# Shared expert's 176 inner columns: blocks of 128 and 48 with a joint gate-and-up product, in place of two blocks of 88

## The chip, the cores and the metric

The kernel runs on one core of a Trainium2 chip. The metric is the device time of one execution in microseconds (us), lower is better; the median of several runs is quoted. All arithmetic that matters here is in float32.

## The reference

Two layers are applied to 32 tiles of 128 tokens with 128 features. Each layer adds a cross-attention with an MLP, and then a mixture of experts. The part that changes is the *shared expert* of the first layer's mixture, which every token passes, beside the 8 of 64 routed experts that a token is sent to:

```
def _mlp(x, gw, uw, dw):
    return jax.nn.silu(x @ gw.T) * (x @ uw.T) @ dw.T
...
routed = jnp.einsum('eth,te->th', expert_out, rw)
shared = _mlp(x, Sg, Su, Sd)          # Sg, Su: 176 x 128, Sd: 128 x 176
out = (routed + shared).reshape(B, S, H)
```

`x` is the normalised input; the result is scaled by tanh of a gate and added to the residual `X`. A routed expert has 88 inner columns, the shared one 176.

## The kernel before

The 32 tiles go in two chunks (`c` = 0, 1) of 16 tiles, and a chunk in groups of 4 tiles (512 tokens), so that a product has 512 moving columns. Every engine (PE for products, ACT for activations and evacuations, DVE for element-wise work, POOL for indirect DMAs, SP for plain DMAs) has a program of its own, written out by hand; semaphores tie them together. In order of time the stages are attention of chunk 0, `ffn(0)` (MLP, then the router's logits and the choice of experts), attention of chunk 1, `ffn(1)`, `experts(0)`, `experts(1)`, and a stream of layer-2 work to the end.

POOL sends the rows of a chunk to their experts' slots with 128 indirect DMAs (`scatter(c)`, line 964: 16 tiles by 8 experts); a chunk's `experts(c)` loads slots (SP, line 862), and stores results (SP, line 866). SP waits for the whole of `scatter(c)` before the first load of `experts(c)` (line 859). `scatter(1)` runs while `experts(0)` runs; it starts when DVE has written the row numbers (line 1657).

The shared expert's eight groups `g` are computed in two places.

*Groups 0 to 3 in `ffn(0)`.* `shared_up(g)` on PE makes four products (gate and up of block 0 into banks 1 and 2, lines 1921 and 1922, then of block 1 into banks 3 and 4). ACT's `shared_out(g)` turns each gate into a silu (line 1105) and copies each up product to SBUF (line 1106). DVE's `shared_h(g)` multiplies them (line 1452), PE's `shared_down(g)` makes eight products of 128 columns, two to a tile (line 1933), and DVE's `shared_x(g)` adds the result to `X` (line 1456). Groups 2 and 3 are placed inside the start of chunk 1's attention: PE's `between()` runs the logits (line 1913), `shared_up(2)`, `shared_down(1)`, `shared_up(3)` and the ranks, and only then the query product of the attention (line 1799), which waits for ACT's inputs (lines 1008, 1010). On ACT these stand behind `shared_out(3)` and the ranks' evacuation (line 1071).

*Groups 4 to 7 in `experts(0)`.* The loop over slots has one step `k` per 4 slots: PE makes hT (line 2002), T (line 1985), then raises `e_a`; the experts' gate and up (line 1993) and down products (line 2012), then raises `e_b`. ACT evacuates T (line 1142) and hT (line 1154) after `e_a` and makes the silu (line 1148) after `e_b`; DVE scales the output (line 1696) and multiplies (line 1683) after `e_b`. From step `SHARED` = 20 on, a group's work is laid out over five steps through the single bank 7, each piece at the head of PE's step: j = 0 gate, 1 up, 2 gate, 3 up (line 2026), 4 down (line 2030). At j = 0 and 2 ACT makes a silu out of the bank (line 1161); at j = 1 and 3 DVE multiplies it with the bank (line 1725); at j = 4 DVE adds to `X` (line 1727). So each evacuation has the rest of its step, and the next piece waits for it at the head of the next step:

```
elif j < 4:
    pe.wait_ge(r_si if j % 2 else r_h, 2 * g + (j + 1) // 2)
else:
    pe.wait_ge(r_h, 2 * g + 2)
```

Of the kernel before, what the change touches and what calls it, by code (L numbers as in the profile page):

```python
# [31 lines left out]
ALU = mybir.AluOpType  # L32
ACT = mybir.ActivationFunctionType
AX_X = mybir.AxisListType.X

P = 128
D = 128
# [4 lines left out]
E, NG, EI = 64, 8, 88  # L42
# [7 lines left out]
GC = TC // G  # L50
# [10 lines left out]
V_BQ, V_BK, V_GATES, V_END = 25, 26, 27, 31  # L61

R_LN1G, R_LN1B, R_BO, R_B2, R_BV, R_GBIAS, R_GB1, R_END = 0, 128, 256, 384, 512, 640, 704, 720

C_ID, C_UP, C_STEP, C_SLOT, C_HOT = 0, 128, 256, 272, 274

# [29 lines left out]
def build(nc, a):  # L96
    one = lambda i: bass.ds(i, 1)
    ctx = ExitStack()
    with ctx:
        def sb(name, shape, dt=F32):  # L100
            return ctx.enter_context(nc.sbuf_tensor("sb_" + name, shape, dt))

        def sem(name):
# [16 lines left out]
        A1 = sb("A1", [P, 7 * 1024])  # L120
# [5 lines left out]
        CON = sb("CON", [P, C_HOT])  # L126
        TG = sb("TG", [P, 4])
        GWT = sb("GWT", [P, E])
        SGW = sb("SGW", [P, 4, EI])
        SDW = sb("SDW", [EI, 2, D])  # L130
        UPB = sb("UPB", [P, P], BF16)
        ONB = sb("ONB", [P, P], BF16)
        SELB = sb("SELB", [P, TC, E], BF16)
# [4 lines left out]
        ZT = sb("ZT", [P, G * D])  # L138
# [12 lines left out]
        PS = ctx.enter_context(nc.psum_tensor("PS", [P, 8, 512], F32))  # L151
# [10 lines left out]
        XT = A1[:, 2048:2560]  # L162
        TMP = A1[:, 2560:3072]
        XT4 = [Yf[:, 512 * g:512 * (g + 1)] for g in range(B // G)]
        SIL = A1[0:EI, 2560:3072]
        SHH = [ZT[0:EI, :], A1[0:EI, 6656:7168]]
        SIL2, SHH2 = ([A1[0:EI, i + 2048 * u:i + 1024 + 2048 * u].rearrange("p (c n) -> p c n", c=2) for u in range(2)]
                      for i in (3072, 4096))

        RS, RC, RA, RB, RK = (RT5[:, 1024 * i:1024 * (i + 1)] for i in range(5))  # L170
# [50 lines left out]
        ld_c, ld_w, ld_m, ld_r, ld_wgu, ld_wd, ld_l = (sem(n) for n in (  # L221
            "ld_const", "ld_attn", "ld_mlp", "ld_route", "ld_wgu", "ld_wd", "ld_layer2"))
# [12 lines left out]
        r_z, r_t, r_te, r_l, r_gu, r_si, r_h, r_o, r_x = (sem("rt_" + n) for n in (  # L235
            "z", "zT", "zT_out", "logit", "gu", "silu", "h", "o", "x"))
# [23 lines left out]
        def bank(n, k=1, p0=0, p1=P):  # L260
            return PS[p0:p1, n:n + k, :].rearrange("p a n -> p (a n)")
# [2 lines left out]

        hT_bank = PS[0:EI, 5, :].rearrange("p (t n) -> p t n", t=G)

        def shared_step(c, k):
            n = k - SHARED
            return (n // 5 + GC, n % 5) if c == 0 and 0 <= n < 5 * GC else None

        def a_sig(c, k):
            return c * SIG + k + 3
# [529 lines left out]
        def _(sp):  # L802
# [15 lines left out]
            sp.dma_start(W1[:], a["w1"]).then_inc(ld_m, 16)  # L818
            sp.dma_start(W2[:], a["w2"]).then_inc(ld_m, 16)
            sp.dma_start(GWT[:], a["gwT"]).then_inc(ld_r, 16)  # L820
            sp.dma_start(SGW[:, :, :], a["sgu"]).then_inc(ld_r, 16)
            sp.dma_start(SDW[:, :, :], a["sd"]).then_inc(ld_r, 16)
            sp.wait_ge(cbf, 1)

# [170 lines left out]
        def _(act):  # L995
# [81 lines left out]
            def ffn(c):  # L1077
                lo = c * GC

                def z_out(g):  # L1080
                    act.wait_ge(m_t, g + 1)
                    nc.scalar.activation(XT, bank(0), ACT.Identity, bias=VEC[:, V_LN2B:V_LN2B + 1],
                                         scale=VEC[:, V_LN2G:V_LN2G + 1]).then_inc(m_te, 1)

                def gelu(g, part=range(4)):
                    for n in part:
                        act.wait_ge(m_h, g * 4 + (n + 1))
                        nc.scalar.activation(HT[:, n, :], bank(1 + n), ACT.Gelu,
                                             bias=VEC[:, V_B1 + n:V_B1 + n + 1]).then_inc(m_he, 1)

                def rows_out(i):
                    act.wait_ge(r_t, lo + i + 1)
                    nc.scalar.activation(XT4[lo + i], bank(ZBANK[i % 2]), ACT.Copy).then_inc(r_te, 1)

                def scores(h):
                    act.wait_ge(r_l, 2 * c + h + 1)
                    nc.scalar.activation(RS[:, 512 * h:512 * (h + 1)], bank(6), ACT.Sigmoid).then_inc(t_s, 1)

                def shared_out(g):
                    if g >= 2:  # L1100
                        act.wait_ge(r_h, 2 * g - 2)
                        act.wait_ge(r_o, g - 1)
                    for n in range(2):
                        act.wait_ge(r_gu, 2 * g + n + 1)
                        nc.scalar.activation(SIL2[g % 2][:, n, :], bank(1 + 2 * n, 1, 0, EI), ACT.Silu)
                        nc.scalar.activation(SHH2[g % 2][:, n, :], bank(2 + 2 * n, 1, 0, EI), ACT.Copy).then_inc(r_si, 1)

                for i in range(GC - 1):
                    z_out(lo + i)
                    gelu(lo + i)  # L1110
                z_out(lo + GC - 1)
                rows_out(0)
                rows_out(1)
                gelu(lo + GC - 1, range(0, 2))
                scores(0)
                gelu(lo + GC - 1, range(2, 4))
                if c == 0:
                    shared_out(0)
                    shared_out(1)
                rows_out(2)  # L1120
                rows_out(3)
                scores(1)
                if c == 0:
                    shared_out(2)
                    shared_out(3)
                ranks_out(c, 0)
                if c == 0:
                    attention(c + 1, True)
                total_out(c, 0, 6)
                if c == 0:  # L1130
                    ranks_out(c, 1)

            def experts(c):
# [21 lines left out]
                                         ACT.Copy).then_inc(e_hte, 1)  # L1155

                def shared(k, g, j):
                    if j % 2 == 0 and j < 4:
                        act.wait_ge(e_a, a_sig(c, k))
                        act.wait_ge(r_h, 2 * g + j // 2)  # L1160
                        nc.scalar.activation(SIL, bank(7, 1, 0, EI), ACT.Silu).then_inc(r_si, 1)

                for k in range(-2, SS + 1):
                    if k + 2 < SS:
# [24 lines left out]
        def _(dve):  # L1189
# [257 lines left out]

            def shared_h(g):
                h = SHH2[g % 2]
                for n in range(2):  # L1450
                    dve.wait_ge(r_si, 2 * g + n + 1)
                    v.tensor_tensor(h[:, n, :], SIL2[g % 2][:, n, :], h[:, n, :], ALU.mult).then_inc(r_h, 1)

            def shared_x(g):
                dve.wait_ge(r_o, g + 1)
# [218 lines left out]
            def experts(c):  # L1674
# [45 lines left out]
                    start = (c - 1) * TC  # L1720
                def shared(k, g, j):
                    dve.wait_ge(e_a, a_sig(c, k))
                    if j % 2:
                        dve.wait_ge(r_si, 2 * g + j // 2 + 1)
                        v.tensor_tensor(SHH[j // 2], SIL, bank(7, 1, 0, EI), ALU.mult).then_inc(r_h, 1)
                    if j == 4:
                        v.scalar_tensor_tensor(X[:, tiles(g), :], t3(bank(7)), TG[:, 1:2], X[:, tiles(g), :], ALU.mult,
                                               ALU.add).then_inc(r_x, 1)

# [34 lines left out]
        def _(pe):  # L1764
# [113 lines left out]
            def ffn(c):  # L1878
# [36 lines left out]
                    ins.then_inc(r_l, 1)  # L1915

                def shared_up(g):
                    for n in range(2):
                        if g:
                            pe.wait_ge(r_si, 2 * g + n - 1)  # L1920
                        mm(bank(1 + 2 * n, 1, 0, EI), SGW[:, 2 * n, :], XT4[g], start=True, stop=True)
                        mm(bank(2 + 2 * n, 1, 0, EI), SGW[:, 2 * n + 1, :], XT4[g], start=True,
                           stop=True).then_inc(r_gu, 1)

                def shared_down(g):
                    pe.wait_ge(r_h, 2 * g + 2)
                    if g:
                        pe.wait_ge(r_x, g)
                    else:
                        pe.wait_ge(m_x, GC + 1)  # L1930
                    for t in range(G):
                        for n in range(2):
                            ins = mm(PS[:, 5, t * D:(t + 1) * D], SHH2[g % 2][:, n, t * P:(t + 1) * P], SDW[:, n, :],
                                     start=(n == 0), stop=(n == 1))
                    ins.then_inc(r_o, 1)

                T(lo)
# [38 lines left out]
            def experts(c):  # L1976
# [39 lines left out]
                def shared(g, j):  # L2016
                    if j == 0:
                        pe.wait_ge(r_x, g)
                        if g == GC:
                            pe.wait_ge(t_rout, NRK + 4)  # L2020
                    elif j < 4:
                        pe.wait_ge(r_si if j % 2 else r_h, 2 * g + (j + 1) // 2)
                    else:
                        pe.wait_ge(r_h, 2 * g + 2)
                    if j < 4:
                        mm(bank(7, 1, 0, EI), SGW[:, j, :], XT4[g], start=True, stop=True)
                    else:
                        for t in range(G):
                            for n in range(2):
                                mm(PS[:, 7, t * D:(t + 1) * D], SHH[n][:, t * P:(t + 1) * P], SDW[:, n, :],  # L2030
                                   start=(n == 0), stop=(n == 1))

                experts_of = {}
# [100 lines left out]
```

## Time and profile before

| | us |
|---|---|
| median of 3 runs | 1180.41 |
| lowest and highest of them | 1175.01, 1181.0 |
| span of the profiled execution, first to last instruction | 1179.7 |
| PE busy in it | 1072.7 (91%) |
| DVE, ACT, POOL busy | 848.0, 630.7, 509.3 |

The whole time of the profiled execution is not listed apart from its span; the span is 0.7 us under the median, so that little lies around it. Busy shares are averages over stages with different limits. A line number is a line of the kernel. In a row of the timeline the first two numbers are start and duration in us, a bracket is the idle time before it and what ended it. A float32 product of 512 columns shows as two matmul instructions.

### The profile page before, as it was taken

Reading aid. Unit: us, or ns where it says so; the run is one execution under the profiler, and the core shown is the slowest. Engines: PE = TensorE matmul, PEld = TensorE weight load, DVE = VectorE, ACT = ScalarE, POOL = GpSimd, SP = SyncE. Lnnn points to the kernel's source line nnn. Section 1 sums busy time; section 2 is a strip of 40 time slices with the busy share of each in tenths; the row PEclk is TensorE's granted clock in tenths of the full one; section 3 lists DMA queues with packets and bytes.
Section 4 is the critical chain, followed back from the end, with each engine's and each line's share of the span. In section 5 each row is a group of like instructions: output and inputs, shape, how many; then the busy total and the mean of one; then the engine's idle time right before and its main releaser. Section 6 shows DMA issues by size and latency. Waiting matters only on the chain.

```text
span 1179.7 us, 20216 instructions
## 1 busy us (share of the span) xinstructions
PE 1072.7 (91%) x6233; PEld 748.6 (63%) x6233; DVE 848.0 (72%) x2842; ACT 630.7 (53%) x1078; POOL 509.3 (43%) x520
## 2 busy tenths in 40 slices
PE   4999998875899998969999969899899999999998
PEld 2556665653566665669988959889784445444443
DVE  4988887777798886687854526678574888888643
ACT  2555664523556664435544425445336667776775
POOL 0000000000677776016777777777525777771000
PEclk9999999978899999979999979899888999999999
DMA  9999200000111113226666756566544543554331
GB/s 272 315 284 326 87 1 1 1 1 1 38 50 52 52 52 88 56 81 217 220 188 213 225 176 211 176 198 191 162 149 166 198 156 123 183 205 162 121 151 53
DMA packets 104414, 165.21 MB, mean 140 GB/s; under 512 B 13423, under 2 KB 63063, under 8 KB 99673
## 3 DMA queue, kind: packets, MB, share of 16 engines
q1 hardware_dynamic: 87806, 130.39, 33.7%
q0 software_dynamic: 16512, 33.59, 9.7%
q8 instruction: 54, 0.88, 0.3%
q14 instruction: 42, 0.34, 0.1%
HBM read 94.46 MB, written 69.47 MB: 139 GB/s over the span
## 4 chain that ended last, share of the span: by engine, by line
PE 70%; DVE 21%; issue 4%; ACT 4%; DMA 1%; SPq 0%; DVEq 0%; ACTq 0%
PE PS L1993 9%; PE PS L2012 7%; PE PS L728 6%; PE PS L718 6%; PE PS L1837 5%; PE PS L1827 4%; PE PS L1804 4%; PE PS L1820 4%; PE PS L1799 4%; PE PS L1985 3%; PE PS L2002 3%; PE PS L1812 2%; PE PS L1897 2%; DVE sb_A L551 2%; PE PS L1890 2%
## 5 line engine op out<-in xcount | busy, mean ns | idle before, releaser
L964 POOL DMA_INDIRECT sorted_rows<-sb_XR,sb_POS x256 | 250.4, 978 | 438.4 <-PE PS L1812 299.8
L983 POOL DMA_INDIRECT sb_Y<-sorted_out,sb_POS x256 | 256.4, 1002 | 117.5 <-issue 67.8
L1993 PE MATMUL PS<-sb_WGU,sb_A 128*128 x768 | 137.6, 324 | 0.0
L728 PE MATMUL PS<-sb_A,sb_RT 128*128 128x512 f32 x256 | 131.8, 599 | 3.6 <-DVE sb_A L551 3.4
L1696 DVE TENSOR_TENSOR sb_A<-PS,sb_A 128x512 f32<-128x512 f32 x96 | 66.3, 690 | 94.8 <-PE PS L2012 94.3
L551 DVE SCALAR_TENSOR_TENSOR sb_A<-sb_A,sb_RW 128x512 f32<-128x512 f32 x124 | 84.9, 689 | 62.2 <-ACT sb_A L400 61.5
L1993 PEld LDWEIGHTS PS<-sb_WGU,sb_A 128*128 128x128 f32 x768 | 121.6, 198 | 0.0
L718 PE MATMUL PS<-sb_WGU,sb_RT 128*128 128x512 f32 x224 | 115.7, 598 | 0.0
L2012 PE MATMUL PS<-sb_RW,sb_A 88*128 x768 | 106.3, 283 | 9.1 <-DVE sb_A L1696 8.9
L394 ACT ACTIVATE sb_A<-PS,sb_A 128x512 f32<-128x512 f32 x128 | 87.4, 683 | 49.0 <-PE PS L718 47.9
L2012 PEld LDWEIGHTS PS<-sb_RW,sb_A 88*128 88x128 f32 x768 | 100.4, 198 | 12.0 <-issue 12.0
L400 ACT ACTIVATE sb_A<-sb_A 128x512 f32<-128x512 f32 x128 | 91.2, 714 | 25.7 <-DVE sb_A L551 25.7
L1142 ACT ACTIVATE sb_A<-PS 128x512 f32<-128x512 f32 x96 | 57.3, 597 | 79.4 <-PE PS L1985 79.4
L728 PEld LDWEIGHTS PS<-sb_A,sb_RT 128*128 128x128 f32 x256 | 47.2, 190 | 70.0 <-issue 51.5
L1298 DVE TENSOR_REDUCE sb_N<-sb_A 128x16 f32<-128x1024 f32 x64 | 77.6, 1213 | 10.9 <-ACT sb_A L1016 10.8
L1303 DVE TENSOR_TENSOR sb_A<-PS,sb_RN 128x1024 f32<-128x1024 f32 x64 | 78.2, 1222 | 2.2
L1029 ACT ACTIVATE sb_A<-PS 128x1024 f32<-128x1024 f32 x48 | 49.2, 1024 | 51.4 <-PE PS L1820 30.7
L1827 PEld LDWEIGHTS PS<-sb_AW,sb_A 128*64 128x64 f32 x1024 | 55.2, 137 | 28.7 <-ACT sb_A L1029 24.7
L1985 PE MATMUL PS<-sb_CON,sb_A 128*128 128x128 f32 x384 | 61.3, 285 | 9.8 <-issue 8.2
L1799 PE MATMUL PS<-sb_AW,sb_RT 128*128 128x512 f32 x128 | 63.9, 623 | 2.6 <-ACT sb_RT L1010 2.6
L1827 PE MATMUL PS<-sb_AW,sb_A 128*64 128x128 f32 x1024 | 63.0, 276 | 2.2 <-ACT sb_A L1029 2.2
L1804 PE MATMUL PS<-sb_AW,sb_RT 128*77 128x512 f32 x128 | 63.6, 620 | 0.0
(325 smaller groups left out, 1947.6 us busy)
## 6 DMA issues: line engine op xcount, KB each, us to landing
sb_RW<-routing SPq DMA_DIRECT2D x31, 1024.0 KB, 5.3
sorted_rows<-sb_RT SPq DMA_DIRECT2D x2, 12288.0 KB, 77.6
sb_A<-sorted_rows SPq DMA_DIRECT2D x96, 256.0 KB
sorted_out<-sb_A SPq DMA_DIRECT2D x96, 256.0 KB
sb_WGU<-in_wgu SPq DMA_DIRECT2D x1, 5664.0 KB, 60.6
sorted_rows<-sb_XR,sb_POS POOLq DMA_INDIRECT x256
sb_Y<-sorted_out,sb_POS POOLq DMA_INDIRECT x256
sb_RW<-in_wd SPq DMA_DIRECT2D x1, 2816.0 KB
```

Of the source, the lines that this page charges most:

```text
L400: nc.scalar.activation(SG[j % 2], HM[j % 4], ACT.Silu, scale=-ALPHA, bias=CAP[:, E1:E1 + 1]).then_inc(l_sg, 1)
L551: v.scalar_tensor_tensor(SX[k % 4], SG[k % 2], (LIMIT + 1.0) / ALPHA, weights, ALU.mult, ALU.mult).then_inc(l_sx, 1)
L718: mm(bank(j % 4), W1E[:, j % E1, :], tt(j // E1), start=True, stop=True).then_inc(l_h, 1)
L728: mm(bank(4 + g % 2), W2E[:, e, :], SX[k % 4], start=False, stop=(e == E1 - 1)).then_inc(l_y, 1)
L964: pool.indirect_dma_start(out=xs[c], in_=XR[:, t, :], in_offset=None, out_offset=bass.IndirectOffsetOnAxis(ap=POS[:, b * TOPK + k:b * TOPK ...
L983: pool.indirect_dma_start(out=GBUF[r][:, k * D:(k + 1) * D], out_offset=None, in_=ys[c], in_offset=bass.IndirectOffsetOnAxis(ap=POS[:, b * ...
L1799: ins = mm(PS[:, 1 + j, :], QNT, WQ[:, 512 * j:512 * (j + 1)], start=True, stop=True)
L1804: ins = mm(PS[0:NC_CTX, 3 + j, :], KNT, WK[:, 512 * j:512 * (j + 1)], start=True, stop=True)
L1827: ins = mm(PS[r:r + DH, 5 + h // 8, (h // 2 % 4) * D:(h // 2 % 4 + 1) * D], PB[:, h * DH:(h + 1) * DH], WH[:, h, :], start=True, stop=True)
L1985: ins = nc.tensor.transpose(PS[:, 0, t * P:(t + 1) * P], XB[i % 4][:, t, :], ID)
L1993: ins = mm(gu_bank[i % 2][:, t, 0:1 + 2 * EI], EXT[i % 2][:, t * P:(t + 1) * P], WGU[:, e[t], :], start=True, stop=True)
L2012: ins = mm(PS[:, 6, t * D:(t + 1) * D], EHT[i % 2][:, t * P:(t + 1) * P], WD[:, e[t], :], start=True, stop=True)
```

## The change

The 176 inner columns are cut in blocks of 128 and 48. The first block's gate and up weights are two products of 128 columns as before; the last 48 gate columns and the last 48 up columns stand in one weight tile of 112 columns (gate in columns 0 to 47, up in 64 to 111, zeros between), so that one product gives both, in two partition ranges of one bank. A group has three products in place of four. The down products contract 128 and 48 rows in place of twice 88.

In `ffn(0)` ACT makes the second silu and the second copy out of the two ranges of bank 3. In `experts(0)` a group takes four steps in place of five: j = 0 gate, 1 up, 2 both, 3 down. At j = 2 ACT makes the silu of 48 rows and then a new copy of the 48 up rows to SBUF, and DVE multiplies the two in the same step; PE's down at j = 3 waits for that product.

```diff
-            return (n // 5 + GC, n % 5) if c == 0 and 0 <= n < 5 * GC else None
+            return (n // 4 + GC, n % 4) if c == 0 and 0 <= n < 4 * GC else None
...
+                    act.wait_ge(r_gu, 2 * g + 1)
+                    nc.scalar.activation(SIL2[g % 2][:, 0, :], bank(1), ACT.Silu)
+                    nc.scalar.activation(SHH2[g % 2][:, 0, :], bank(2), ACT.Copy).then_inc(r_si, 1)
+                    act.wait_ge(r_gu, 2 * g + 2)
+                    nc.scalar.activation(SIL2[g % 2][0:S_LO, 1, :], bank(3, 1, 0, S_LO), ACT.Silu)
+                    nc.scalar.activation(SHH2[g % 2][0:S_LO, 1, :], bank(3, 1, S_HI, S_HI + S_LO),
+                                         ACT.Copy).then_inc(r_si, 1)
...
+                    elif j == 2:
+                        act.wait_ge(e_a, a_sig(c, k))
+                        act.wait_ge(r_h, 2 * g + 1)
+                        nc.scalar.activation(SIL[0:S_LO, :], bank(7, 1, 0, S_LO), ACT.Silu)
+                        nc.scalar.activation(SHH[1], bank(7, 1, S_HI, S_HI + S_LO), ACT.Copy).then_inc(r_si, 1)
...
-                    if j % 2:
-                        dve.wait_ge(r_si, 2 * g + j // 2 + 1)
-                        v.tensor_tensor(SHH[j // 2], SIL, bank(7, 1, 0, EI), ALU.mult).then_inc(r_h, 1)
-                    if j == 4:
+                    if j == 1:
+                        dve.wait_ge(r_si, 2 * g + 1)
+                        v.tensor_tensor(SHH[0], SIL, bank(7), ALU.mult).then_inc(r_h, 1)
+                    if j == 2:
+                        dve.wait_ge(r_si, 2 * g + 2)
+                        v.tensor_tensor(SHH[1], SIL[0:S_LO, :], SHH[1], ALU.mult).then_inc(r_h, 1)
+                    if j == 3:
...
+                    if g:
+                        pe.wait_ge(r_si, 2 * g - 1)
+                    mm(bank(1), shared_w[0], XT4[g], start=True, stop=True)
+                    mm(bank(2), shared_w[1], XT4[g], start=True, stop=True).then_inc(r_gu, 1)
+                    if g:
+                        pe.wait_ge(r_si, 2 * g)
+                    mm(bank(3, 1, 0, S_END - S_GU), shared_w[2], XT4[g], start=True, stop=True).then_inc(r_gu, 1)
...
+                    elif j == 1:
+                        pe.wait_ge(r_si, 2 * g + 1)
+                    elif j == 2:
+                        pe.wait_ge(r_h, 2 * g + 1)
                     else:
+                        pe.wait_ge(r_si, 2 * g + 2)
                         pe.wait_ge(r_h, 2 * g + 2)
```

The two weight tiles `SGW` and `SDW` grow from 352 to 368 columns and from 88 to 128 partitions, and are filled by one DMA each as before.

## Rows read from the trace of the kernel before

**Rows 1.** The page's first line: the profiled execution's span.
```profile
span 1179.7 us, 20216 instructions
```

**Rows 2.** Chain of work that ended last, where chunk 0 hands over to chunk 1.
```profile
688.89 8.21 issue
```

**Rows 3.** SP queue's waits, 500 to 760 us: total, times, longest.
```profile
SPq L859 <- DMA sorted_rows<-sb_XR,sb_POS: 2.9, 1, 2.9
```

**Rows 4.** Timeline of POOL and the SP queue, 505 to 700 us.
```profile
524.65 0.96 POOL L964 DMA_INDIRECT sorted_rows<-sb_XR,sb_POS  x1 [58.11 <-DVE sb_POS L1657]
...
677.73 12.24 SPq L866 DMA_DIRECT2D sorted_out<-sb_A  x6
...
690.63 0.96 POOL L964 DMA_INDIRECT sorted_rows<-sb_XR,sb_POS  x1 [0.30 <-issue]
...
692.92 0.32 SPq L871 DMA_DIRECT2D sb_AW<-in_ctx  x1
```

**Rows 5.** Timeline of PE in experts(0): a plain step, and the first group.
```profile
578.67 0.60 PE L2002 MATMUL PS<-sb_CON,sb_A 128*88 128x128 f32 x4
...
581.64 1.02 PE L2026 MATMUL PS<-sb_Y,sb_SGW 128*88 128x512 f32 x2
...
589.30 1.03 PE L2026 MATMUL PS<-sb_Y,sb_SGW 128*88 128x512 f32 x2
...
593.13 1.02 PE L2026 MATMUL PS<-sb_Y,sb_SGW 128*88 128x512 f32 x2
...
596.96 0.39 PE L2030 MATMUL PS<-sb_SDW,sb_ZT 88*128 88x128 f32 x2
...
601.72 1.02 PE L2026 MATMUL PS<-sb_Y,sb_SGW 128*88 128x512 f32 x2
```

**Rows 6.** Timeline of ACT and DVE in the same group, j = 2 and 3.
```profile
591.73 0.58 ACT L1154 ACTIVATE sb_A<-PS 88x512 f32<-88x512 f32 x1
...
592.21 0.59 ACT L1161 ACTIVATE sb_A<-PS 88x512 f32<-88x512 f32 x1
...
593.39 0.69 DVE L1696 TENSOR_TENSOR sb_A<-PS,sb_A 128x512 f32<-128x512 f32 x1 [0.33 <-PE PS L2012]
...
595.07 0.68 DVE L1725 TENSOR_TENSOR sb_A<-sb_A,PS 88x512 f32<-88x512 f32 x1
```

**Rows 7.** Line 1106, ACT's copy out of a bank: ns min/median/max.
```profile
L1106 ACT ACTIVATE sb_A<-PS x8: 583/584/602, 242.3 to 274.2; 88x512 f32<-88x512 f32 x8
```

**Rows 8.** Line 2026, weight loads: ns min/median/max.
```profile
L2026 PEld LDWEIGHTS PS<-sb_Y,sb_SGW x32: 152/158/159, 581.5 to 653.4; 128*88 128x88 f32 x32
```

**Rows 9.** Timeline of PE in ffn(0), after groups 0 and 1.
```profile
255.31 3.78 PE L1933 MATMUL PS<-sb_SDW,sb_A 88*128 88x128 f32 x16 [5.82 <-DVE sb_A L1452]
```

**Rows 10.** Chain of work that ended last, groups 2 and 3 in ffn(0).
```profile
262.82 1.75 PE PS L1921 x2
...
267.59 0.86 PE PS L1922 x2
...
272.81 0.87 PE PS L1922 x2
273.71 0.59 ACT sb_A L1105
...
275.97 1.98 PE PS L1799 x4
```

**Rows 11.** Timeline of DVE behind them.
```profile
281.75 0.75 DVE L1456 SCALAR_TENSOR_TENSOR sb_X<-PS,sb_TG,sb_X 128x512 f32<-128x512 f32 x1 [1.44 <-PE PS L1933]
```

**Rows 12.** Windows: length, busy PE, PEld, DVE, ACT, POOL, PEclk, DMA share, GB/s.
```profile
250.00:255.00 5.00, 0.00 (x0) 0.00 (x0) 4.76 (x28) 1.40 (x2) 0.00 (x0) 0.50 0.00 0
...
263.00:267.00 4.00, 4.00 (x6) 1.16 (x5) 2.44 (x7) 1.07 (x2) 0.00 (x0) 0.50 0.00 0
267.00:271.00 4.00, 4.00 (x23) 2.67 (x22) 0.65 (x1) 2.71 (x5) 0.00 (x0) 0.99 0.00 0
```

**Rows 13.** DMA issues: count, KB each, us from issue to landing.
```profile
sorted_rows<-sb_RT SPq DMA_DIRECT2D x2, 12288.0 KB, 77.6
```

More of the change, by code:

```diff
@@ L63 @@
 R_LN1G, R_LN1B, R_BO, R_B2, R_BV, R_GBIAS, R_GB1, R_END = 0, 128, 256, 384, 512, 640, 704, 720
+S_G, S_U, S_GU, S_END = 0, 128, 256, 368
+S_LO, S_HI = 48, 64
 C_ID, C_UP, C_STEP, C_SLOT, C_HOT = 0, 128, 256, 272, 274
@@ L128, in build @@
         GWT = sb("GWT", [P, E])
-        SGW = sb("SGW", [P, 4, EI])
-        SDW = sb("SDW", [EI, 2, D])
+        SGW = sb("SGW", [P, S_END])
+        SDW = sb("SDW", [P, 2, D])
         UPB = sb("UPB", [P, P], BF16)
@@ L164, in build @@
         XT4 = [Yf[:, 512 * g:512 * (g + 1)] for g in range(B // G)]
-        SIL = A1[0:EI, 2560:3072]
-        SHH = [ZT[0:EI, :], A1[0:EI, 6656:7168]]
-        SIL2, SHH2 = ([A1[0:EI, i + 2048 * u:i + 1024 + 2048 * u].rearrange("p (c n) -> p c n", c=2) for u in range(2)]
+        SIL = A1[:, 2560:3072]
+        SHH = [ZT[:, :], A1[0:S_LO, 6656:7168]]
+        SIL2, SHH2 = ([A1[:, i + 2048 * u:i + 1024 + 2048 * u].rearrange("p (c n) -> p c n", c=2) for u in range(2)]
                       for i in (3072, 4096))
@@ L265, in build @@
         hT_bank = PS[0:EI, 5, :].rearrange("p (t n) -> p t n", t=G)
+        shared_w = [SGW[:, i:j] for i, j in ((S_G, S_U), (S_U, S_GU), (S_GU, S_END))]
         def shared_step(c, k):
             n = k - SHARED
-            return (n // 5 + GC, n % 5) if c == 0 and 0 <= n < 5 * GC else None
+            return (n // 4 + GC, n % 4) if c == 0 and 0 <= n < 4 * GC else None
         def a_sig(c, k):
@@ L820, in _ @@
             sp.dma_start(GWT[:], a["gwT"]).then_inc(ld_r, 16)
-            sp.dma_start(SGW[:, :, :], a["sgu"]).then_inc(ld_r, 16)
+            sp.dma_start(SGW[:], a["sgu"]).then_inc(ld_r, 16)
             sp.dma_start(SDW[:, :, :], a["sd"]).then_inc(ld_r, 16)
@@ L1102, in shared_out @@
                         act.wait_ge(r_o, g - 1)
[L1103 to L1106, printed above, removed]
+                    act.wait_ge(r_gu, 2 * g + 1)
[5 more added lines that the diff above has]
+                                         ACT.Copy).then_inc(r_si, 1)
                 for i in range(GC - 1):
@@ L1157, in shared @@
                 def shared(k, g, j):
-                    if j % 2 == 0 and j < 4:
+                    if j == 0:
                         act.wait_ge(e_a, a_sig(c, k))
-                        act.wait_ge(r_h, 2 * g + j // 2)
-                        nc.scalar.activation(SIL, bank(7, 1, 0, EI), ACT.Silu).then_inc(r_si, 1)
+                        act.wait_ge(r_h, 2 * g)
+                        nc.scalar.activation(SIL, bank(7), ACT.Silu).then_inc(r_si, 1)
+                    elif j == 2:
[3 more added lines that the diff above has]
+                        nc.scalar.activation(SHH[1], bank(7, 1, S_HI, S_HI + S_LO), ACT.Copy).then_inc(r_si, 1)
                 for k in range(-2, SS + 1):
@@ L1449, in shared_h @@
                 h = SHH2[g % 2]
-                for n in range(2):
+                for n, m in enumerate((P, S_LO)):
                     dve.wait_ge(r_si, 2 * g + n + 1)
-                    v.tensor_tensor(h[:, n, :], SIL2[g % 2][:, n, :], h[:, n, :], ALU.mult).then_inc(r_h, 1)
+                    v.tensor_tensor(h[0:m, n, :], SIL2[g % 2][0:m, n, :], h[0:m, n, :], ALU.mult).then_inc(r_h, 1)
             def shared_x(g):
@@ L1917, in shared_up @@
                 def shared_up(g):
[L1918 to L1923, printed above, removed]
+                    if g:
[5 more added lines that the diff above has]
+                    mm(bank(3, 1, 0, S_END - S_GU), shared_w[2], XT4[g], start=True, stop=True).then_inc(r_gu, 1)
                 def shared_down(g):
@@ L1931, in shared_down @@
                     for t in range(G):
-                        for n in range(2):
-                            ins = mm(PS[:, 5, t * D:(t + 1) * D], SHH2[g % 2][:, n, t * P:(t + 1) * P], SDW[:, n, :],
-                                     start=(n == 0), stop=(n == 1))
+                        for n, m in enumerate((P, S_LO)):
+                            ins = mm(PS[:, 5, t * D:(t + 1) * D], SHH2[g % 2][0:m, n, t * P:(t + 1) * P],
+                                     SDW[0:m, n, :], start=(n == 0), stop=(n == 1))
                     ins.then_inc(r_o, 1)
@@ L2020, in shared @@
                             pe.wait_ge(t_rout, NRK + 4)
-                    elif j < 4:
-                        pe.wait_ge(r_si if j % 2 else r_h, 2 * g + (j + 1) // 2)
+                    elif j == 1:
+                        pe.wait_ge(r_si, 2 * g + 1)
+                    elif j == 2:
+                        pe.wait_ge(r_h, 2 * g + 1)
                     else:
+                        pe.wait_ge(r_si, 2 * g + 2)
                         pe.wait_ge(r_h, 2 * g + 2)
-                    if j < 4:
-                        mm(bank(7, 1, 0, EI), SGW[:, j, :], XT4[g], start=True, stop=True)
+                    if j < 2:
+                        mm(bank(7), shared_w[j], XT4[g], start=True, stop=True)
+                    elif j == 2:
+                        mm(bank(7, 1, 0, S_END - S_GU), shared_w[2], XT4[g], start=True, stop=True)
                     else:
                         for t in range(G):
-                            for n in range(2):
-                                mm(PS[:, 7, t * D:(t + 1) * D], SHH[n][:, t * P:(t + 1) * P], SDW[:, n, :],
+                            for n, m in enumerate((P, S_LO)):
+                                mm(PS[:, 7, t * D:(t + 1) * D], SHH[n][0:m, t * P:(t + 1) * P], SDW[0:m, n, :],
                                    start=(n == 0), stop=(n == 1))
@@ L2095 @@
     con[:, C_SLOT + 1] = 2 * np.arange(P) + 1
+    sg, su, sd = (t(i["L0_ffn_" + n].T) for n in ("Sg", "Su", "Sd"))
+    sgu = np.zeros((P, S_END), np.float32)
+    sgu[:, S_G:S_U], sgu[:, S_U:S_GU] = sg[:, 0:P], su[:, 0:P]
+    sgu[:, S_GU:S_GU + S_LO], sgu[:, S_GU + S_HI:S_END] = sg[:, P:], su[:, P:]
+    sdw = np.zeros((P, 2, D), np.float32)
+    sdw[:, 0], sdw[0:S_LO, 1] = sd[0:P], sd[P:]
     arrays = {
@@ L2107 @@
         "wd": t(i["L0_ffn_Wd"].transpose(2, 0, 1)),
-        "sgu": t(np.stack([i["L0_ffn_Sg"][:EI], i["L0_ffn_Su"][:EI], i["L0_ffn_Sg"][EI:], i["L0_ffn_Su"][EI:]])
-                 .transpose(2, 0, 1)),
-        "sd": t(i["L0_ffn_Sd"].reshape(D, 2, EI).transpose(2, 1, 0)),
+        "sgu": sgu,
+        "sd": sdw,
         "wqT1": t(i["L1_xattn_Wq"].T),
```

## The prediction

> **What bounds the kernel now.** I read the page first: the profiled execution spans 1179.7 us [rows 1], which is 0.7 us under the median of the runs, 1180.41. The sum below is made against the span and then carried to the median. PE is busy for 91% of it, so a change that takes eight 512-column products from PE looks like a gain of eight products. Whether it is one depends on the two places where they stand, so I followed the chain of work that ended last through both.
>
> In experts(0) that chain is PE alone, step after step, up to 688.89 us, and there it breaks: PE is idle for 8.21 us [rows 2]. The reader should ask who ends this gap, since the chain only calls it "issue". The waits of the SP queue answer: before experts(1) may load, SP waits for scatter(1), and this wait lasts 2.9 us [rows 3]. The timeline shows the race. POOL begins scatter(1) at 524.65, released by DVE's row numbers, and issues the last of its DMAs at 690.63; SP's six last stores of experts(0) are issued by 677.73 + 12.24 = 689.97, and SP goes on at 692.92 [rows 4]. So POOL's scatter, not PE, ends this stage, by 2.9 us. What PE gains in experts(0) is not seen at the end, and what it loses is not seen up to 2.9 us. What happens before 524.65 is seen in full, as it moves the start of the scatter.
>
> In ffn(0) the chain runs through DVE around groups 0 and 1: when PE comes to their down products at 255.31 it has been idle for 5.82 us, waiting for DVE [rows 9]. Through groups 2 and 3 the chain is PE's products, then ACT's last silu at 273.71, ACT's evacuations, and the query product of chunk 1's attention at 275.97 [rows 10].
>
> **The change, part by part.**
>
> *Groups 0 and 1, ffn(0): two products go, worth nothing.* They end some 1.7 us earlier (two times 0.86, the price of a product at full clock [rows 10]), but PE then waits for DVE, for 5.82 us as it is [rows 9]. If that cover were gone the gain would be 1.7 us.
>
> *Groups 2 and 3, ffn(0): two products go, worth 1.5 us.* Both stand on the chain. Group 2's first three products run at the lower clock (1.75 us for the first [rows 10]); the one that is gone is the fourth, at full clock: 0.86. Group 3's fourth is worth 0.87 [rows 10]. PE is through 1.73 us earlier, at about 273.68 - 1.73 = 271.95. ACT gains a little less: its last silu followed PE at 273.71; now its first silu of the group follows the second product, at about 271.95 - 0.86 + 0.1 = 271.2, and two ACT instructions of 512 columns start 0.48 us apart each (591.73 to 592.21 [rows 6]), so the last silu starts at 271.2 + 2 x 0.48 = 272.2. That is 1.5 us earlier, and so are the evacuations behind it and the query product. ACT's work keeps its size if its time goes by columns and not by partitions. DVE shows this: 512 columns take 0.69 us on 128 partitions and 0.68 on 88 [rows 6]. For ACT I take the same; the spread of one copy, 583 to 602 ns [rows 7], bounds it at 0.02 either way.
>
> Does it carry on? DVE stands behind with 1.44 us to spare before it takes the group 2 result [rows 11]. DVE's own work moves forward with the down products of group 1, 0.86, so it falls back by 1.5 - 0.86 = 0.64 against PE, under 1.44. What follows is attention of chunk 1, ffn(1) and the row numbers, each waiting for the one before, and so the start of scatter(1) moves by 1.5 us, and with it the 692.92 and the rest. Between the ends nothing (DVE or ACT absorbs it) and 1.73 (all of PE's), I take 1.5.
>
> *Groups 4 to 7, experts(0): a gain and a new stall.* A step with a product takes 593.13 - 589.30 = 3.83 us, a plain one 581.64 - 578.67 = 2.97, so the product costs 0.86 [rows 5]. Four go: -3.44. The weight loads grow from 88 columns, 158 ns [rows 8], to 128 or 112, in proportion 0.04 to 0.07 us each, and run beside the products; exposed in full, two loads to each of twelve products would cost about 1.5 us.
>
> The new stall: before, each evacuation had until the head of the next step, and the multiply stood behind the last up product in the middle of its step: in group 4 DVE's second multiply ran from 595.07 to 595.75, and PE's down came at 596.96, so 1.2 us were spare [rows 5, 6]. Now silu, copy and multiply all fall into step j = 2. I put them on the step that began at 589.30, where the silu started at 592.21, 2.91 into it. The copy starts 0.48 later, at 3.39, and takes 0.58 [rows 7]: 3.97. DVE's multiply of 512 columns takes 0.68 [rows 6], and so ends at about 4.7. But PE reaches its down products at 3.83. With some 0.1 for the two semaphores, PE stands still for 4.8 - 3.83, about 1.0 us, in each of four groups: +4.0. Behind the waiting down product stand PE's hT, T and everything of the next step; behind the waiting multiply DVE's output scaling (593.39 in that step [rows 6]) and its next multiply move by some 0.6, which PE asks for only in a later step. ACT's next silu is not moved, since the copy fits into the time before `e_b`. The bounds of the stall are 0, if copy and multiply go twice as fast on 48 rows and overlap, and 1.3, if they follow with no overlap; so experts(0) changes by something from -3.4 to +1.8, and I take +0.6. All of it lies within the scatter's 2.9 us [rows 3], so it counts as nothing. If that cover were gone, it would count in full.
>
> *Loads.* 16 more columns on 128 partitions and 40 more partitions are 48 KB in two DMAs near the start, used first in ffn(0). All of chunk 0's attention hides them; without it they would cost some 0.3 us, at the pace of the zero writes behind them (12288 KB in 77.6 us [rows 13]).
>
> Sum: 1179.7 - 1.5 = 1178.2 for the span, 1178.9 against the median.
>
> **The rivals.**
>
> *The clock stays down for longer (slower than before).* In the 5 us with no PE work PE's granted clock is 0.50, which is 1.2 GHz, and stays there while PE is fully busy; it is 0.99, 2.4 GHz, from 267 on, so it rises in the middle of group 2's dense products [rows 12]. The change removes the fourth of these, and the third ends near 267.6, hardly after the rise. If the rise misses, the 4.9 us of PE work up to the end of group 3 can take twice as long. From 3 us more at the lower level the 1.5 are gone; with 5 to 9.8 us it costs 2.5 to 4.9, which gives 1181.4 to 1183.8. For it: the thin margin of 0.6 us. Against: PE's work from 255.31 to 267 is the same as before, and the rise comes within it. The Trainium skill (TensorE: Matmul & The Clock Gate, section HAM oscillation — how this bites in real kernels) warns that a wait between bursts of products lets the clock fall and that the next burst starts at half rate; the trace agrees at 255, and by that rule fewer products in a burst leave more of it slow, which is this rival's 1181.4 to 1183.8. Chance 0.13.
>
> *PE's gain in experts(0) reaches the end.* No stall at j = 3 and no hold by the scatter: -3.44 more, 1175.5. For it: the chain is PE throughout. Against: SP's wait of 2.9 us. Chance 0.10.
>
> *ffn(0)'s gain is absorbed.* DVE or ACT sets the query product's time: 1180.4. Chance 0.10.
>
> *The stall is larger than the cover.* With s for one stall, 4 s - 3.44 passes 2.9 from s = 1.6 on, and eats up the 1.5 at 1.96; at 2.2 it gives 1181.4. For it: two engines' work is added to one step. Against: the sum of 1.0 above. Chance 0.05.
>
> **How the numbers follow.** My forecast, 1178.9, has the remaining 0.62; by its own terms it reaches from 1178.7 (all 1.73) to 1180. The range goes down past the second case and up into the clock's: 1174.5 to 1183.0; the three runs of before lie 6 us apart, so its ends are about that far. No change can be told within 0.5%, 5.9 us. Only the second case with a favourable run passes that downward: 0.09 for faster; only the clock's or the stall's upper ends upward: 0.06 for slower; 0.85 for neither.
>
> **What would show it.** Right: the query product after group 3 comes some 1.5 us sooner; scatter(1) starts near 523.1 and SP still waits for it before experts(1), by some 2 us; in experts(0) four steps with j = 3 are preceded by an idle PE of about 1 us released by DVE; a group lasts 20.08 (581.64 to 601.72 [rows 5]) - 3.83 + 1.0, about 17.3 us. Wrong: no wait of SP for the scatter, no such stall, a lower clock past 268 us, or a shift at 524.65 other than 1 to 2 us.

## The result and the profile after

The changed kernel takes 1204.28 us in the median of 4 runs (1202.97 to 1206.8), the kernel before 1180.7 in 4 runs of the same series (1175.01 to 1184.04). The ratio is 1.0208, 95% interval 1.0183 to 1.0233: 2% slower, where 1178.9 was forecast, and outside the range. The profiled execution of the changed kernel took 1202.97 us with a span of 1201.2, that is 21.5 more than the span of before [rows 1].

The lines of the changed kernel that answer to those of before: 1936, 1937 and 1940 are the three products of `shared_up` (gate, up, both), 1950 is `shared_down` in ffn(0), 1109 to 1113 are ACT's silus and copies there, 1815 is the query product; in experts(0) 2046 and 2048 are the products, 2052 the down products, 1173 and 1174 ACT's silu and new copy, 1741 DVE's second multiply, 2010 and 2029 the experts' products, 1709 DVE's output scaling; 969 is the scatter, 988 the gather, 871 and 876 the stores and the first DMA after SP's wait.

First the chain of work that ended last, in ffn(0) from the down product of group 0 on (start, duration, what):

```profile
255.48 5.86 PE PS L1950 x16
...
265.26 1.81 PE PS L1936 x2
267.07 1.71 PE PS L1937 x2
268.78 1.32 PE PS L1940 x2
270.10 3.14 PE PS L1950 x16
...
274.29 0.87 PE PS L1937 x2
275.27 0.60 ACT sb_A L1109
...
278.76 2.77 PE PS L1815 x4
...
284.33 3.15 PE PS L1950 x16
...
288.47 4.60 PE PS L1950 x16
```

The products that were to go are gone: three of `shared_up` stand where four stood [rows 10]. But the down products, which the forecast left as they were, have grown. Group 0's sixteen instructions take 5.86 us where they took 3.78 [rows 9], both at the lower clock; the next two sets take 3.14 and 3.15 at full clock, the last 4.60. The query product comes at 278.76, 2.8 us later than before [rows 10], and not 1.5 sooner.

The same in experts(0), a down product of group 4 on PE and its weight loads (PEld), in the timeline of the changed kernel:

```profile
606.57 0.30 PEld L2052 LDWEIGHTS PS<-sb_SDW,sb_ZT 128*128 128x128 f32 x2 [1.19 <-ACT sb_A L1174]
606.60 0.46 PE L2052 MATMUL PS<-sb_SDW,sb_ZT 128*128 128x128 f32 x2 [1.03 <-DVE sb_A L1741]
606.99 0.29 PEld L2052 LDWEIGHTS PS<-sb_SDW,sb_A 48*128 48x128 f32 x2
606.99 0.48 PE L2052 MATMUL PS<-sb_SDW,sb_A 48*128 48x128 f32 x2
607.41 0.30 PEld L2052 LDWEIGHTS PS<-sb_SDW,sb_ZT 128*128 128x128 f32 x2
```

and in that of the kernel before, where each product had 88 rows:

```profile
596.85 0.30 PEld L2030 LDWEIGHTS PS<-sb_SDW,sb_ZT 88*128 88x128 f32 x2
596.96 0.39 PE L2030 MATMUL PS<-sb_SDW,sb_ZT 88*128 88x128 f32 x2
597.08 0.30 PEld L2030 LDWEIGHTS PS<-sb_SDW,sb_A 88*128 88x128 f32 x2
597.18 0.39 PE L2030 MATMUL PS<-sb_SDW,sb_A 88*128 88x128 f32 x2
```

Two things are to be seen. The idle time of 1.03 us before the first down product, released by DVE's multiply, is the stall that was forecast, at the size that was forecast. And from product to product it is now 0.42 us (606.99 to 607.41), where it was 0.22 (596.96 to 597.18). Before, the next weights began to load 0.1 us ahead of their product; now load and product begin together, as if the load had waited for the product before it to leave the array.

The hand-over from chunk 0 to chunk 1, in the timelines of POOL and of the SP queue of the changed kernel:

```profile
536.86 0.96 POOL L969 DMA_INDIRECT sorted_rows<-sb_XR,sb_POS  x1 [62.41 <-DVE sb_POS L1670]
...
701.86 0.95 POOL L969 DMA_INDIRECT sorted_rows<-sb_XR,sb_POS  x1 [0.30 <-issue]
718.87 0.99 POOL L988 DMA_INDIRECT sb_Y<-sorted_out,sb_POS  x1 [16.06 <-DMA sorted_out<-sb_A]
```

```profile
700.96 15.23 SPq L871 DMA_DIRECT2D sorted_out<-sb_A  x7
716.29 0.33 SPq L876 DMA_DIRECT2D sb_AW<-in_ctx  x1
```

The scatter starts 12.2 us later than before, and SP goes on 23.4 later, at 716.29 [rows 4]. SP no longer waits for the scatter, which issued its last DMA at 701.86; it waits for its own stores, and so for PE. The cover of 2.9 us [rows 3] is used up and 11 us more are in the open.

Third, the granted clock (PEclk, the third number from the end; 1.00 is 2.4 GHz and 0.50 is 1.2) in windows around the down products of group 5:

```profile
620.70:625.60 4.90, 3.87 (x27) 3.14 (x26) 2.36 (x7) 3.08 (x6) 3.83 (x4) 1.00 0.68 212
625.60:629.60 4.00, 4.00 (x17) 2.79 (x18) 1.30 (x5) 0.00 (x0) 2.88 (x3) 0.80 0.47 143
629.60:634.00 4.40, 4.40 (x19) 4.34 (x19) 0.75 (x1) 1.08 (x2) 3.46 (x5) 0.50 0.41 105
```

In the middle of the drawn-out down products PE falls to the lower level, in a stage where it never left the upper one before. In the trace of after this happens twice in experts(0), at 628 and at 668 us; busy time of PE times one minus the granted clock gives 3.4 us lost each time.

Where the 21.5 us of span came from, by milestones of the two traces:

| stretch | before | after | more |
|---|---|---|---|
| start to first down product of ffn(0) | 255.31 | 255.48 | 0.2 |
| to the query product | 20.66 | 23.28 | 2.6 |
| to DVE's row numbers of chunk 0 (292.92, after 301.33) | 16.95 | 22.57 | 5.6 |
| to the start of scatter(1) | 231.73 | 235.53 | 3.8 |
| to SP's going on after the scatter | 168.27 | 179.43 | 11.2 |
| to the end | 486.78 | 484.91 | -1.9 |

In the fourth row 3.1 us are a fall of the clock at 474 us, in the MLP of chunk 1, that the profiled execution of before did not have there; nothing in the change touches that place.

### The profile page after: what moved, and what is told of

Its sections match the earlier page's. It is cut to its first block, busy times and chain, and to the rows that moved or that the text cites. A ratio compares the mean times of both kernels' runs of the same rounds, so it can differ in the third digit from the quotient of the medians.

```text
span 1201.2 us, 20188 instructions
## 1 busy us (share of the span) xinstructions
PE 1091.8 (91%) x6217; PEld 760.0 (63%) x6217; DVE 848.0 (71%) x2842; ACT 633.0 (53%) x1082; POOL 511.5 (43%) x520
## 4 chain that ended last, share of the span: by engine, by line
PE 71%; DVE 20%; ACT 4%; issue 4%; DMA 1%; SPq 0%; DVEq 0%; ACTq 0%
PE PS L2010 8%; PE PS L733 7%; PE PS L723 7%; PE PS L2029 6%; PE PS L1853 4%; PE PS L1843 4%; PE PS L1820 4%; PE PS L1815 4%; PE PS L1836 4%; PE PS L2002 3%; PE PS L2019 3%; PE PS L1828 2%; PE PS L1913 2%; PE PS L1906 2%; DVE sb_A L556 2%
## 5 line engine op out<-in xcount | busy, mean ns | idle before, releaser
L988 POOL DMA_INDIRECT sb_Y<-sorted_out,sb_POS x256 | 259.9, 1015 | 125.8 <-issue 68.3
L1311 DVE TENSOR_REDUCE sb_N<-sb_A 128x16 f32<-128x1024 f32 x64 | 77.6, 1213 | 11.2 <-ACT sb_A L1021 11.2
```

Source lines behind the costliest of these rows:

```text
L988: pool.indirect_dma_start(out=GBUF[r][:, k * D:(k + 1) * D], out_offset=None, in_=ys[c], in_offset=bass.IndirectOffsetOnAxis(ap=POS[:, b * ...
```

## The experiments

Two theories stood against each other. Theory A: the price is in the down products, where a product of 128 rows and one of 48 take turns. Theory B: the price is the new stall at j = 3 and the lower clock behind it. All ratios below are against the kernel before on the same chip, with 95% intervals.

**full_rows: all down products with 128 rows.**

```diff
-                        for n, m in enumerate((P, S_LO)):
+                        for n, m in enumerate((P, P)):
```

in both places, with `SHH[1]` widened to all partitions; rows 48 to 127 of the second block's weights are zeros.

> The changed kernel, but the second half of every down product contracts all 128 rows (the weight rows 48 to 127 are zeros), so that all products of a group have the same row count; the new stall at j = 3 stays. Theory A (a product that follows one with another row count, 128 after 48 or 48 after 128, is late by about 0.2 us at full clock): sixteen instructions of a group take 1.8 us again in place of 3.15 to 3.4, PE loses only the stall, SP waits for scatter(1) again, and the time is 1176 to 1183. Theory B (the loss is the stall at j = 3, with the clock falling after it): the time stays above 1195.

It took 1178.87 us (10 runs), ratio 0.9988 (0.9968 to 1.0008). Its chain in ffn(0) and in experts(0):

```profile
262.29 1.78 PE PS L1950 x16
...
590.19 0.70 DVE sb_A L1741
...
591.02 2.02 PE PS L2052 x16
...
608.61 2.02 PE PS L2052 x16
```

The down products are back at 1.78, and at 2.02 behind the stall, which is still there (PE follows DVE's multiply). The whole 2% is gone with the row count alone, so the stall by itself is not the price, and Theory B falls. The clock in the same stretch of group 5 stays up:

```profile
608.50:611.00 2.50, 2.39 (x21) 2.42 (x22) 1.40 (x5) 0.00 (x0) 1.89 (x3) 1.00 0.49 164
611.00:615.50 4.50, 4.50 (x34) 3.95 (x33) 2.28 (x6) 1.68 (x4) 3.58 (x5) 1.00 0.47 153
```

One part of the expectation missed: SP did not wait for the scatter here. It went on at 688.48, after its stores, some 1.2 us after the scatter would have let it. Three things use up the cover of 2.9 us [rows 3]. The group period is 608.61 - 591.02 = 17.59, so experts(0) costs 1.9 us and not 0.6 (below). The first product of group 4 starts 58.1 us after the scatter here and 57.0 in the trace of before. And POOL issues the whole scatter in 164.9 us (520.18 to 685.03), where before it took 166.0 [rows 4]. The second differs between executions of one kernel (57.9 in full_five, 57.0 in full_five_again), and the third is 164.6 to 165.1 in the traces of all other runs, before48 among them, so that neither is put down to the change.

**five_steps: the stall taken away, the 48 rows kept.** The group's work goes over five steps again; j = 3 has no product, and DVE multiplies there.

```diff
-            return (n // 4 + GC, n % 4) if c == 0 and 0 <= n < 4 * GC else None
+            return (n // 5 + GC, n % 5) if c == 0 and 0 <= n < 5 * GC else None
...
-                    if j == 2:
+                    if j == 3:
                         dve.wait_ge(r_si, 2 * g + 2)
```

> The changed kernel with its 128 and 48 rows, but a group of experts(0) keeps five steps: j = 3 has no product on PE, DVE multiplies there, the down products come at j = 4, so the stall of 1.0 us is gone. Theory A: the gappy down products stay, only 4 us of stall and perhaps 3 us of low clock go: 1195 to 1202. Theory B: 1177 to 1184.

1191.74 us (9 runs), ratio 1.0084 (1.0059 to 1.0108): between the two theories' numbers, 3 us under A's lowest. In the trace each group's down products follow PE's own work without a stall and take 3.14:

```profile
604.67 3.14 PE PS L2052 x16
...
627.05 3.14 PE PS L2052 x16
```

So the stall is worth more in this company than its 4 us. Beside it, the clock falls once in experts(0) here (1.7 us lost, at 607) and twice in the trace of after (3.4 each). How many falls an execution has differs, so that of the 12.5 us between the medians of the two kernels 4.1 are stall and some 5 the clock in experts(0) by these two traces. Of the rest, 1.5 us lie in the fall in the MLP of chunk 1, which loses 1.6 here (at 471) and 3.1 in the trace of after; what remains is open.

**before48: the loss put into the kernel before.** The second block's down product contracts 48 of its 88 rows; rows 48 to 87 of that block are left out of the result.

```diff
-                        for n in range(2):
+                        for n, m in enumerate((EI, 48)):
```

> The kernel before, but the second block's down product contracts 48 of its 88 rows, so rows 48 to 87 of that block are left out of the result; nothing else changes, there is no new stall and no product is saved. Theory A: the loss alone, about 7 us in ffn(0), and in experts(0) four times 1.6 less the 2.9 us for which the scatter hides it, with more low clock: 1188 to 1198. Theory B: 1178 to 1183, as the kernel before.

1193.3 us (4 runs), ratio 1.0121 (1.007 to 1.0172). Less arithmetic, the same instructions, no stall, and 13 us more. The first down products of experts(0):

```profile
604.37 3.14 PE PS L2030 x16
```

against 1.79 for the same sixteen before (596.96 to 598.75 by PE's timeline). This is the price without anything else of the change, and it brings falls of the clock with it: two in experts(0), at 628 and 673, of 1.7 us each.

**full_five: both edits.**

> Both edits: 128 rows in both halves of the down product, and five steps with an empty j = 3. Theory A, with the scatter ending experts(0): within 1.5 us of full_rows, 1175 to 1182, no stall, PE's 3.4 us in experts(0) unseen. If the stall were worth its 4 us at the end, this kernel would be 4 us faster than full_rows. Theory B: 1177 to 1184, and full_rows far above it.

1176.11 us (10 runs), ratio 0.9972 (0.995 to 0.9995). Its SP waits for the scatter again, as the waits of its SP queue show:

```profile
SPq L864 <- DMA sorted_rows<-sb_XR,sb_POS: 3.8, 1, 3.8
```

It is 2.8 us under full_rows by the medians, more than the 1.5 expected; the intervals overlap, and full_rows ended experts(0) about 1 us behind the scatter, which full_five does not.

The four kernels together, as ratios to the kernel before:

| | stall at j = 3 | no stall |
|---|---|---|
| 128 and 48 rows in turn | 1.0208 (the change) | 1.0084 (five_steps) |
| 128 rows throughout | 0.9988 (full_rows) | 0.9972 (full_five) |

The row changes cost 1.1% without the stall and 2.2% with it; the stall costs 0.2%, within the noise, without the row changes and 1.2% with them. So the row changes are needed for the loss, and about half of it comes only where the stall stands beside them.

**grouped: 48 rows kept, the order changed.** The four products of 128 rows come first, then the four of 48.

```diff
-                    for t in range(G):
-                        for n, m in enumerate((P, S_LO)):
+                    for n, m in enumerate((P, S_LO)):
+                        for t in range(G):
...
-                                     SDW[0:m, n, :], start=(n == 0), stop=(n == 1))
+                                     SDW[0:m, n, :], start=(n == 0 and t == 0), stop=(n == 1 and t == G - 1))
```

> The changed kernel with its 128 and 48 rows, but a group's four products of 128 rows come first and its four of 48 rows after them, into the same bank. Theory A1 (the price is that of a change of the row count between one product and the next): seven of the eight changes in a group go, the sixteen instructions take 1.8 to 2.1 us in place of 3.14, and the time is that of full_rows, 1176 to 1184. Theory A2 (products of 48 rows are slow by themselves): still about 3.1 us and 1200 or more.

1179.68 us (10 runs), ratio 1.0017 (0.9989 to 1.0046). In its timeline the two halves of a group:

```profile
611.65 1.13 PE L2052 MATMUL PS<-sb_SDW,sb_ZT 128*128 128x128 f32 x8 [1.03 <-DVE sb_A L1741]
612.71 1.16 PE L2052 MATMUL PS<-sb_SDW,sb_A 48*128 48x128 f32 x8
```

Eight instructions of 48 rows take 1.16 us, as eight of 128 rows do. Products of 48 rows are not slow; it is the change from one row count to the other that costs, and with one change inside a group in place of seven no loss is left that the interval shows. From the first down product to the next product of another kind PE takes 2.15 us here (611.65 to 613.80), 0.29 more than in full_rows (591.02 to 592.88), for one change inside and one behind; with eight changes, in the trace of after, it is 3.31 (606.60 to 609.91). The sixteen take 2.21 behind the stall, just above the 1.8 to 2.1 expected.

**ffn48 and exp48: the 48 rows in one place only.** Both are full_rows with the line above set back to `(P, S_LO)`, in `shared_down` or in `shared`.

> full_rows, with 48 rows in the second half of the down products of ffn(0) alone. Worked out from the two traces, the four groups there lose 2.1, 1.4, 1.35 and 2.2 to 2.6 us, all of it before scatter(1): 7 us over full_rows, and the clock's share of 0 to 3 on top: 1186 to 1190. If ffn(0)'s loss were hidden, 1177 to 1181.

> full_rows, with 48 rows in the second half of the down products of experts(0) alone. There full_rows ends experts(0) some 2 us behind the scatter, so nothing hides a loss: 4 x 1.35 = 5.4 us at full clock, 1184; if stall and slow products together let the clock fall, as in the trace of after at 628 and 668 us (3.4 us each), up to 1191.

ffn48 took 1189.71 us (8 runs), ratio 1.0089 (1.0062 to 1.0116), at the upper end of what was worked out; exp48 1191.9 (4 runs), ratio 1.0102 (1.0045 to 1.0159), 0.9 over it. Against full_rows that is 10.8 and 13.0 us; their sum, 23.9, is the 25.4 by which the changed kernel stands over full_rows, within the intervals. The loss has two halves of like size, and neither is hidden. In the trace of exp48 the clock falls twice in experts(0), at 614 and 655, by 3.4 us each, as in that of after.

**rows64 and rows80: where the price begins.** The second block contracts 64 or 80 rows, the additional ones zero weights.

> The changed kernel with 64 rows in the second half of the down products (rows 48 to 63 of the weights are zeros). If any difference in row count costs, or if it is one between more and not more than half of the array's rows: 3.14 us for the sixteen instructions of a group, as with 48. If 48 costs for being no multiple of 32 or 64: 1.8 us. One look only.

> The changed kernel with 80 rows in the second half of the down products (rows 48 to 79 of the weights are zeros). With 64 rows a group took 3.14 us, as with 48. If any difference in row count between neighbours costs: 3.14 again. If the cost lies between row counts up to 64 and above, as the kernel before suggests, whose 88-row down products stand beside 128-row transposes without a pause: 1.8 us, and a time near full_rows, 1174 to 1183.

One execution each: 1198.06 us with 64 rows, 1180.19 with 80. The instructions of the two heights in experts(0), by form (ns min/median/max), first of rows64, then of rows80:

```profile
L2052 PE MATMUL PS<-sb_SDW,sb_A x32: 272/373/576, 600.6 to 665.3; 64*128 64x128 f32 x32
```

```profile
L2052 PE MATMUL PS<-sb_SDW,sb_A x32: 273/274/275, 591.8 to 645.8; 80*128 80x128 f32 x32
```

Beside 128 rows, 64 cost what 48 cost (373 ns at the median), and 80 cost nothing (274, as the 88 of before: 275). So, beside 128 rows, the border lies between 64 and 80, and not every difference counts.

**full_five_again: the better version once more.**

> The same kernel as full_five in more rounds, as the version that should beat both. Worked out from traces: ffn(0) gives 1.5 us, experts(0) stays hidden behind the scatter, so 1177 to 1180 against a before of about 1180.3, ratio 0.996 to 0.999. If the first reading of 0.9972 holds, its interval stays below 1.

1177.86 us (12 runs), ratio 0.9974 (0.9951 to 0.9996). Twice measured, this version is 0.3% faster than the kernel before, about 3 us, where 1.5 was worked out; the reading of the size is not firmer than the interval, and a sooner rise of the clock in ffn(0) (below), which stands in both traces, was no part of the 1.5.

## Why the prediction was wrong

*The step that failed is one that it did not have.* "The change, part by part" prices the products that go, ACT's and DVE's work, the stall, the weight loads of the gate and up products and the loads from memory. The down products "contract 128 and 48 rows in place of twice 88" stands in the change, and no term of the sum answers to it: sixteen instructions before, sixteen after, and so nothing. The runs put the loss there: with equal rows it is gone, stall and all. A product that follows one on the other side of a border between 64 and 80 rows is late by 0.2 us at full clock (0.42 in place of 0.22, by PE's timelines above), with eight products, and so seven changes between them, to a group and eight groups. At full clock a group's sixteen instructions grow by 3.14 - 1.79 = 1.35 us, at the lower clock by 5.86 - 3.78 = 2.08. A second term was too small in company: the stall, put at nothing under the scatter's cover, is worth about nothing with equal rows, and 1.2% beside the row changes.

In ffn(0) that made 2.08 + 1.36 + 1.35 + 2.56 = 7.35 us on the path, since the chain runs through all four sets; the last term holds a fall of the clock too (granted 0.76 in 288 to 292 us). In experts(0) it made 4 x 1.35 = 5.4, and in the trace of after 6.8 more by the two falls of the clock.

The Trainium skill (TensorEngine Tiling (Array Packing), section When to Use Tiling) gives row tiling of the array as the mode for contractions of at most 64 rows. The Trainium skill's section Tiling Modes on the same page says that changing the tiling mode drains the engine. 64 against 80 rows, grouped against alternating, and the load that begins only with its product agree with the two taken together; that plain products of 48 or 64 rows put the array into another mode, and that it is emptied at each change, is inferred and not itself seen in a trace. The rows of before that the prediction read could not price such a change, since 88 and 128 rows fall on one side of the border.

*Point by point.*

- Groups 0 and 1: the two products are gone and the gain was not seen, as forecast; but the down products that DVE releases at 255 cost 2.08 more.
- Groups 2 and 3: without the row changes, in full_rows, the way from the end of group 3's second product to the query product is 269.56 - 265.96 = 3.6 us, against 275.97 - 271.95 = 4.0 before (271.95 is the end of group 3's second product there, two products of 0.86 and 0.87 ahead of the end of the last, 273.68 [rows 10]). With the 0.86 of group 2 that is 1.3 in place of 1.5. ACT's copy started 0.59 after its silu (276.24 to 276.83 in after's timeline of ACT) where 0.48 was put in.
- The stall: 1.03 us, forecast 1.0. But the down products behind it also take 2.02 in place of 1.79, so a group in full_rows takes 17.59 at first and 17.51 after it, not 17.3: four groups cost up to 4 x (17.59 - 16.25) - 3.44 = 1.9 more, and not 0.6 (16.25 is three steps of 3.83 and one of 4.76 [rows 5]).
- "It counts as nothing", since the scatter hides it: right while PE's loss is under the cover, as in full_five; the trace of full_rows uses the cover up, and the changed kernel passes it by 11 us.
- The rival of the clock named the right sign and the wrong cause. The clock did come back later in ffn(0) (PE lost 7.5 us to it from 249 to 270, by windows of 1 us, 5.9 before), and it fell in experts(0). But with equal rows, with the same product removed and the same stall, it did not fall, and it came back sooner than before: PE lost 2.4 us in the same stretch of full_rows, and 2.1 to 2.3 in full_five, full_five_again, exp48 and rows80. In full_rows the upper level is there from 258 on, where before PE ran at 0.50 up to 267 [rows 12]:

```profile
258.00:260.00 2.00, 2.00 (x16) 1.76 (x16) 0.81 (x2) 0.31 (x1) 0.00 (x0) 0.96 0.00 0
```

  The kernel before had no row changes there either, so that their absence does not explain the sooner rise; with one trace of before, what does stays open.
- The Trainium skill (TensorE: Matmul & The Clock Gate, section HAM oscillation — how this bites in real kernels), on which the prediction drew, puts a fall of the clock down to a wait between bursts of products. The falls at 628 and 668 do not come like that: PE waited 1.03 us ahead of the down products and was then busy without a pause while the clock fell, and with equal rows the same wait brought no fall.
- The rival of a larger stall named the right place, PE's down products at j = 3, and the right point, 1.6 us for a group's delay beyond which the scatter no longer hides it. What passed that point was 1.03 of stall and 1.35 of row changes together.

What full_rows measured, 0.9988, is what the change was worth with the down products that the prediction had assumed. Its 1178.87 us stand beside the 1178.9 of the forecast partly by luck: in its trace the way from the first down product of ffn(0) to the row numbers of chunk 0 is 4.5 us shorter (33.1 against 37.6), of which the products that go are 1.3 and the sooner clock most of the rest; 1.5 us go again in a fall of the clock at 459 us, which the trace of before does not have, and the cover in experts(0) is used up.

## What to carry to other kernels

When blocks are recut, price the contraction as well as the count: products of 48 or 64 rows that take turns with taller ones (128, and 88 beside 48) cost 0.2 us at each turn here, though either kind by itself costs the same (48 rows in grouped, 1.16 us for eight instructions against 1.13 of 128 rows; 64 rows in line 1858 of the kernel before, 272 ns at the median of 32 instructions). Padding with zero weights past the border takes the price away, and putting products of one height together takes most of it, with the same number of products. A cover that hides a loss of 2.9 us is a number to hold against the sum of all that is laid under it, and not against each item.

## What the runs showed that was not expected

- The price of alternating row counts: 1.35 us for a group of sixteen instructions at 2.4 GHz, 2.08 at 1.2 GHz; none between 80 and 128 rows, the full one between 64 and 128.
- The lower clock came in the middle of busy stretches: PE shows 4.00 busy of 4.00 us in the window in which it falls (625.6 to 629.6 in the trace of after), while its down products come at about half the rate of before.
- The count of falls of the clock from group 4 to group 7 differs between the traces (none where the down products there have one height or are grouped, five_steps one, before48, after and exp48 two, rows64 four of 1.7 us), so that a single trace gives the clock's share only roughly.
